# Setup of a fused AdaLN attention and MoE kernel arranged by batch, with filler matmuls in PE's waits

**Profile.** The page is one execution under the profiler, slowest core; times in us unless marked ns, Lnnn a source line. Parts: engine busy times, 40 slices in busy tenths (PEclk is TensorE's granted clock), DMA queues, the critical chain, the costliest instruction groups (busy, mean ns, idle before and its releaser), DMA issues.

```text
span 440.6 us, 8072 instructions
## 1 busy us (share of the span) xinstructions
PE 367.1 (83%) x2552; PEld 321.7 (73%) x2552; DVE 339.0 (77%) x1315; ACT 280.5 (64%) x846; POOL 199.2 (45%) x216
## 2 busy tenths in 40 slices
PE   2768999999999999999999999999747657999200
PEld 0756889998999899899899999888536534787100
DVE  3767798899989989989988998996777775343167
ACT  1438878888887898798888888886410051564103
POOL 4037686853444435444353364265230008777500
PEclk9969999999999999999999999999958859999755
DMA  9896000000000000000000000000079503360053
GB/s 186 256 349 130 0 2 2 1 1 2 1 1 1 2 1 1 1 2 1 1 1 2 0 2 2 0 1 2 1 145 329 103 2 42 48 32 30 0 192 95
DMA packets 35226, 21.74 MB, mean 49 GB/s; under 512 B 16584, under 2 KB 32344, under 8 KB 35056
## 3 DMA queue, kind: packets, MB, share of 16 engines
q1 hardware_dynamic: 31888, 18.32, 16.1%
q0 software_dynamic: 1280, 1.67, 3.9%
q10 hardware_dynamic: 2016, 1.25, 1.0%
HBM read 16.64 MB, written 5.57 MB: 50 GB/s over the span
## 4 chain that ended last, share of the span: by engine, by line
PE 63%; DVE 18%; DMA 7%; ACT 3%; issue 3%; POOL 3%; SPq 3%; POOLq 0%; ACTq 0%; DVEq 0%
PE banks L814 15%; PE banks L816 14%; PE banks L815 14%; PE banks L855 8%; PE banks L1056 4%; DMA mod<-mod_dram 2%; DVE S L1223 2%; DVE kT L1228 2%; PE banks L990 2%; DMA y_got<-ye_dram 1%; DVE u_r L1228 1%; DVE pT L1228 1%; SPq L419 1%; POOL S L536 1%; DMA wmod_sb<-in_L_wmod_dram 1%
## 5 line engine op out<-in xcount | busy, mean ns | idle before, releaser
L536 POOL TENSOR_TENSOR S<-S,rowinv 128x512 f32<-128x512 f32 x64 | 93.9, 1468 | 127.7 <-DVE rowinv L1250 127.6
L640 ACT ACTIVATE S<-S,rowmin 128x128 f32<-128x128 f32 (+1 forms) x256 | 113.6, 447 | 34.9 <-DVE rowmin L1223 34.9
L1223 DVE CUSTOM_DVE_ANT_0 S<-banks,bias_sb 128x128 f32<-128x128 f32 (+1 forms) x256 | 76.0, 352 | 17.3 <-PE banks L816 17.2
L1228 DVE TENSOR_TENSOR pT<-banks,pT 128x512 fp32r<-128x512 f32 x96 | 65.7, 684 | 6.3 <-ACT pT L653 5.9
L855 PE MATMUL banks<-ident,S 128*128 128x128 f32 x384 | 57.7, 273 | 3.4 <-DVE pT L1228 2.6
L653 ACT ACTIVATE pT<-banks 128x512 fp32r<-128x512 f32 x96 | 56.1, 585 | 3.3 <-PE banks L855 3.3
L640 ACT ACTIVATION_READ_ACCUMULATOR S<-S,rowmin 128x1 f32 x256 | 49.0, 191 | 0.0
L855 PEld LDWEIGHTS banks<-ident,S 128*128 128x128 f32 x384 | 44.1, 140 | 4.9 <-DVE pT L1228 3.6
L1228 DVE TENSOR_TENSOR kT<-banks,kT 128x512 fp32r<-128x512 f32 x64 | 43.0, 687 | 5.1 <-ACT kT L683 4.5
L683 ACT ACTIVATE kT<-banks 128x512 fp32r<-128x512 f32 x64 | 37.3, 597 | 13.3 <-PE banks L816 10.2
L1228 DVE TENSOR_TENSOR u_r<-banks,u_r 128x512 fp32r<-128x512 f32 x64 | 43.5, 679 | 3.0 <-ACT u_r L665 3.0
(11 more groups left out here) (270 smaller groups left out, 872.4 us busy)
## 6 DMA issues: line engine op xcount, KB each, us to landing
mod<-mod_dram SPq DMA_DIRECT2D x1, 2304.0 KB, 10.5
bias_sb<-band_dram SPq DMA_DIRECT2D x1, 2048.0 KB, 10.3
y_got<-in_L_ffn_W_dram SPq DMA_DIRECT2D x1, 2048.0 KB, 15.6
ye_dram<-zeros SPq DMA_DIRECT2D x1, 1024.0 KB, 13.9
h_dram<-hn SPq DMA_DIRECT2D x1, 1024.0 KB, 8.8
ye_dram<-hn SPq DMA_DIRECT2D x1, 1024.0 KB, 11.4
y_got<-ye_dram ACTq DMA_DIRECT2D x2, 512.0 KB, 6.3
xr<-in_L_attn_x_dram SPq DMA_DIRECT2D x1, 896.0 KB, 8.3
```

Source lines behind the costliest of these rows:

```text
L536: t_(part, part, rowinv[:, r, HG * k:HG * k + HG].unsqueeze(2) .to_broadcast([P, HG, hi - lo]), op=ALU.mult).then_inc(normed, 1)
L640: nc.scalar.activation(part, part, ACT.Exp, scale=-1.0, bias=rowmin[:, r, k:k + 1], accum_out=rowsum[:, r, k:k + 1]).then_inc(expd, 1)
L1223: v.tensor_tensor_reduce(out=dst, in0=src, in1=row, scale=-1.0, scalar=3e38, op0=ALU.add, op1=ALU.min, accum_out=rowmin[:, r, col:col + 1] ...
L1228: return v.tensor_tensor(dst, src, high.bitcast(f32), op=ALU.subtract)
```

**Starting point.**

- median of 3 runs: 441.89 us (441.37 to 441.9)
- profiled execution: time, span: 442.3 us, 440.6 us
- PE, PEld busy: 367.1 us (83%), 321.7 us (73%)
- DVE, ACT, POOL busy: 339.0 us (77%), 280.5 us (64%), 199.2 us (45%)
- mean granted clock of TensorE: 0.93 of full

**Computes.**

```python
mod = (_silu(c) @ wmod).reshape(8, 6, 1, -1)
sa, ca, ga, sb, cb, gb = (mod[:, k] for k in range(6))
ga = (2 * (ga >= 0) - 1) * jnp.maximum(jnp.abs(ga), 0.25)   # gb likewise
h = _layernorm(x, axis=-1) * (1 + ca) + sa
# attention: scores = q k^T / 8 + bias[rel. distance], causal, softmax, @ v, @ Wp + bp
x = x + ga * attention(h, Wq, Wk, Wv, Wp, bp, rel_table)
h = _layernorm(x, axis=-1) * (1 + cb) + sb
x = x + gb * moe(h)        # top 2 of 8 experts, capacity 320, layer norm with gamma, beta
```

**Change tried.**

- The statistics and the reciprocal root are made first for batches 0 and 1 (four tiles), whose x comes in one load on ACT's queue; the other twelve tiles follow: eight behind batch 0's transposed input, four in step 1, their aggregates at the end of step 1 and their root in single operations in steps 2 and 3.
- ACT instead of DVE copies the modulation rows out of PSUM. Batch 0's scale and shift are spread over the partitions by a PE matmul with a row of ones, and DVE applies them from PSUM; the other batches' still go through DRAM.
- The bias band is made by Pool. The bias is loaded in four parts, one for each group of heads, each with a semaphore of its own; Wv is loaded before modulation is stored.
- Weight groups come in the order 0, 1, 2, 4, 5, 3, and groups 6 and 7 move into step 0. Each of Wq and Wk has its own semaphore.
- `keep_busy` matmuls of constants (512 columns, bf16) are put between PE's setup work: 2, 3, 2 and 5 of them.
- Pool makes batch 1's input in step 0 and the input of batches 2 to 7 in steps 5, 9, ..., 25 (before: in steps 1 to 6); the wait for the modulation of batches 2 to 7 moves to step 4.
- h_r, hTq and kT no longer share memory with the setup's buffers.

```diff
+        h_r = sb("h_r", [P, 2, 2, TPB, C], f32r, attn)
+        hTq = sb("hTq", [P, 2, 2, T], f32r, attn)
+        kT = sb("kT", [P, 2, 2, HG, T], f32r, attn)
         start = ExitStack()
...
-        TRANSPOSES, G_IN_STEP = (0, 1, 2, 3, 8, 9), ((), (8, 9), (10, 11, 12), (13,))
+        TRANSPOSES, G_IN_STEP = (0, 1, 2, 3, 8, 9), ((6, 7), (8, 9), (10, 11, 12), (13,))
+        W_ORDER = (0, 1, 2, 4, 5, 3, 6, 7, 8, 9, 10, 11, 12, 13)
+        MOD_BANK = 3
...
-            sp.dma_start(xr[:, TPB:, :], x_tiles[:, TPB:, :]).then_inc(ld_x, 16)
-
+            sp.dma_start(xr[:, 2 * TPB:, :], x_tiles[:, 2 * TPB:, :]).then_inc(ld_x, 16)
+            def bias_of(g):
+                sp.dma_start(bias_sb[:, HG * g:HG * g + HG, :],
+                             bass.AP(band_dram.tensor, HG * g * BAND, [[1, P], [BAND, HG], [1, T]])).then_inc(ld_bias[g], 16)
+            sp.wait_ge(band_made, 1)
+            sp.dma_start(band_dram, band[:, :]).then_inc(st_band, 16)
+            sp.dma_start(wv[:, :, :], Wv.rearrange("h c d -> c h d")).then_inc(ld_wp, 16)
             sp.wait_ge(modrow_made, 1)
             sp.dma_start(mod_dram, modrow[:, :, :].rearrange("b a n -> b (a n)")).then_inc(st_mod, 16)
-            sp.wait_ge(band_made, 1)
-            sp.dma_start(band_dram, band[:, :]).then_inc(st_band, 16)
+            sp.wait_ge(st_band, 16)
+            bias_of(0)
             sp.wait_ge(st_mod, 16)
             sp.dma_start(mod[:, 0:2, :, :].rearrange("p b a n -> p b (a n)"), mod_dram[0:2, :].partition_broadcast(P)
                          ).then_inc(ld_mod0, 16)
-            sp.wait_ge(st_band, 16)
-            sp.dma_start(bias_sb[:, :, :], bass.AP(band_dram.tensor, 0, [[1, P], [BAND, H], [1, T]])
-                         ).then_inc(ld_bias, 16)
-            sp.dma_start(wv[:, :, :], Wv.rearrange("h c d -> c h d")).then_inc(ld_wp, 16)
             sp.dma_start(wp_sb[:, :, :], Wp.rearrange("(g p) n -> p g n", p=P)).then_inc(ld_wp, 16)
+            for g in range(1, NHG):
+                bias_of(g)
...
             def step(m, at, w):
-                if at == 0:
-                    pool.wait_ge(stats_made, 1)
-                    pool.wait_ge(ld_mod0, 16)
-                if at == 1:
+                if at == NHG:
                     pool.wait_ge(ld_modr, 16)
+                    pool.wait_ge(stats_made, 2)
...
-                if at < B - 1:
-                    input_of(at + 1)
-                if at == B - 1:
+                if at == 0:
+                    pool.wait_ge(stats_made, 1)
+                    pool.wait_ge(ld_mod0, 16)
+                    input_of(1)
+                if at % NHG == 1 and 1 <= w_at(at) < B - 1:
+                    input_of(w + 1)
+                if at == NHG * B - NHG + 1:
                     nc.gpsimd.memset(hn[:, NT:, :], 0.0).then_inc(hn_chain, 4)
...
-            act.dma_start(xr[:, 0:TPB, :], x[0].rearrange("(t p) n -> p t n", p=P)).then_inc(ld_x0, 16)
+            act.dma_start(xr[:, 0:2 * TPB, :], x[0:2].rearrange("b (t p) n -> p (b t) n", p=P)).then_inc(ld_x0, 16)
...
-            for q in range(8):
+            act.wait_ge(mod_ready, 2)
+            rows = modrow[:, :, :].rearrange("b a n -> b (a n)")
+            nc.scalar.activation(rows[:, 0:512], banks[0:B, 0, :], ACT.Copy).then_inc(rows_copied, 1)
+            nc.scalar.activation(rows[:, 512:MODS * C], banks[0:B, 1, 0:MODS * C - 512], ACT.Copy).then_inc(rows_copied, 1)
+            for q in W_ORDER[0:6]:
                 weights_out(q)
...
+            def keep_busy(bank, times, columns=512):
+                for _ in range(times):
+                    mm(banks[:, bank, 0:columns], ones_bf[:, :], keep_on[:, 0:columns], start=True, stop=True)
...
-            for q in range(8):
+            keep_busy(HT0, 2)
+            for q in W_ORDER[0:2]:
                 weights(q)
-
+            keep_busy(HT0, 3)
+            pe.wait_ge(scales_made, 1)
+            pe.wait_ge(one_made, 1)
+            mm(banks[:, MOD_BANK, 0:2 * C], one_row[:, :], modrow[0:1, SA:CA + 1, :].rearrange("b a n -> b (a n)"),
+               start=True, stop=True).then_inc(mod_spread, 1)
+            weights(W_ORDER[2])
+            keep_busy(HT0, 2)
             pe.wait_ge(hcur_made, 1)
             for t in range(TPB):
                 last = tr(banks[:, HT0, t * P:(t + 1) * P], hn[:, t, :], ident[:, :])
             last.then_inc(hT_ready, 1)
+            for q in W_ORDER[3:6]:
+                weights(q)
+            keep_busy(MOD_BANK, 5)
...
+                    if at == 2:
+                        pe.wait_ge(wt_low, 4)
...
                     if at == 0:
-                        pe.wait_ge(wt_low, 4)
+                        pe.wait_ge(wt_low, 2)
...
+            own, rest = slice(0, 2 * TPB), slice(2 * TPB, NT)
             dve.wait_ge(ld_x0, 16)
-            dve.wait_ge(ld_x, 16)
-            for t in range(NT):
-                last = v.bn_stats(stats[:, t, :], xr[:, t, :])
-            link(last)
-            for t in range(NT):
-                last = v.bn_aggr(mv[:, t, :], stats[:, t, :])
-            link(last)
+            link(spreads(own))
+            link(moments(own))
...
+            dve.wait_ge(rows_copied, 2)
+            v.tensor_scalar(scales, scales, 1.0, None, op0=ALU.add).then_inc(scales_made, 1)
+            dve.wait_ge(hn0_made, 1)
+            dve.wait_ge(mod_spread, 1)
+            link(v.tensor_tensor(hn[:, 0:TPB, :], hn[:, 0:TPB, :], spread(CA), op=ALU.mult))
+            v.tensor_tensor(hn[:, 0:TPB, :], hn[:, 0:TPB, :], spread(SA), op=ALU.add).then_inc(hcur_made, 1)
...
+            dve.wait_ge(ld_x, 16)
+            spreads(slice(rest.start, NT - 4)).then_inc(spread_made, 1)
+            for q in (4, 5):
+                weight_low(q)
...
+                if at in (2, 3) and place in PLACES[at]:
+                    ln1(PLACES[at][place])
...
+                if at == 1:
+                    spreads(slice(NT - 4, NT)).then_inc(spread_made, 1)
...
+                if at == 0:
+                    for q in (6, 7):
+                        weight_low(q)
+                if at == 1:
+                    dve.wait_ge(spread_made, 2)
+                    moments(rest).then_inc(ln1_dve, 1)
```

More of the change, by code:

```diff
@@ L169, in adaln_attention_moe_kernel @@
         wv = sb("wv", [P, H, D], f32, start)
+        one_row = sb("one_row", [1, P], f32, start)
         start.close()
-        h_r = sb("h_r", [P, 2, 2, TPB, C], f32r, attn)
-        hTq = sb("hTq", [P, 2, 2, T], f32r, attn)
-        kT = sb("kT", [P, 2, 2, HG, T], f32r, attn)
         u_r = sb("u_r", [P, 2, 2, HG, T], f32r, attn)
@@ L214, in adaln_attention_moe_kernel @@
         ld_x0 = sem("ld_x0")
-        ld_x, ld_w, ld_wp, ld_c, ld_mod, ld_tab, ld_small, ld_bias, st_band = (
-            sem(n) for n in ("ld_x", "ld_w", "ld_wp", "ld_c", "ld_mod", "ld_tab", "ld_small",
-                             "ld_bias", "st_band"))
+        ld_x, ld_wq, ld_wk, ld_wp, ld_c, ld_mod, ld_tab, ld_small, st_band = (
+            sem(n) for n in ("ld_x", "ld_wq", "ld_wk", "ld_wp", "ld_c", "ld_mod", "ld_tab", "ld_small", "st_band"))
+        ld_bias = [sem(f"ld_bias{g}") for g in range(NHG)]
+        one_made, band_part, scales_made, mod_spread, hn0_made, spread_made, ln1_dve, rows_copied = (
+            sem(n) for n in ("one_made", "band_part", "scales_made", "mod_spread", "hn0_made", "spread_made", "ln1_dve", "rows_copied"))
         ld_w1, ld_w2, ld_b2 = sem("ld_w1"), sem("ld_w2"), sem("ld_b2")
@@ L401, in _ @@
             sp.dma_start(wmod_sb[:, :], wmod).then_inc(ld_mod, 16)
-            sp.dma_start(wqk[:, 0, :, :], Wq.rearrange("h c d -> c h d")).then_inc(ld_w, 16)
-            sp.dma_start(wqk[:, 1, :, :], Wk.rearrange("h c d -> c h d")).then_inc(ld_w, 16)
+            sp.dma_start(wqk[:, 0, :, :], Wq.rearrange("h c d -> c h d")).then_inc(ld_wq, 16)
+            sp.dma_start(wqk[:, 1, :, :], Wk.rearrange("h c d -> c h d")).then_inc(ld_wk, 16)
             x_tiles = x.rearrange("b (t p) n -> p (b t) n", p=P)
-            sp.dma_start(xr[:, TPB:, :], x_tiles[:, TPB:, :]).then_inc(ld_x, 16)
+            sp.dma_start(xr[:, 2 * TPB:, :], x_tiles[:, 2 * TPB:, :]).then_inc(ld_x, 16)
[5 more added lines that the diff above has]
+            sp.dma_start(wv[:, :, :], Wv.rearrange("h c d -> c h d")).then_inc(ld_wp, 16)
             sp.wait_ge(modrow_made, 1)
             sp.dma_start(mod_dram, modrow[:, :, :].rearrange("b a n -> b (a n)")).then_inc(st_mod, 16)
-            sp.wait_ge(band_made, 1)
-            sp.dma_start(band_dram, band[:, :]).then_inc(st_band, 16)
+            sp.wait_ge(st_band, 16)
+            bias_of(0)
             sp.wait_ge(st_mod, 16)
@@ L463, in _ @@
                                     ).then_inc(id_made, 1)
+            nc.gpsimd.memset(one_row[:, :], 1.0).then_inc(one_made, 1)
             nc.gpsimd.memset(zeros[:, :], 0.0).then_inc(zero_set, 1)
@@ L489, in _ @@
             t_ = nc.gpsimd.tensor_tensor
+            far = T - REL - 1
+            pool.wait_ge(ld_tab, 32)
```

(78 more changed lines are left out.)

**Outcome.** The kernel now needs 1.8% more time.

The changed kernel takes 449.64 us (median of 4 runs, 448.75 to 452.61) against 441.89 us before: a ratio of 1.0175, 95% interval 1.0145 to 1.0205. It is 7.75 us slower. The profiled execution took 449.22 us, with a span of 447.5 us against 440.6.

A forecast was written before the change was run, and what follows sets the result against it. PE was taken as the limit. Setup -6.2, clock -1, Pool's wait -0.8, weight products +1.3 and DVE's moved work +0.7 summed to -6.0 us: 435.8 us, range 432.8 to 439.0.

The forecast's parts named there:

- what setup gives back should reach the end: After setup: PE is later busy 8.00 of 8.00 us, so time saved in setup should shorten the whole kernel.
- The setup's gain: Batch 0's setup: normalized rows near 10.5 us, PE's first product about 19.8 us instead of 26.04, gain 6.2 us.
- the twelve fillers: PE's queue before batch 0's first product: twelve filler matmuls of about 0.23 us each, 2.8 us.
- the last wait: PE's queue before batch 0's first product: waits counted at roughly 1 us.
- the four transposed groups: PE's queue after the modulation products end at 8.83 us: four transposed groups, 3.67 us.
- the two weight products: PE's queue before batch 0's first product: two of the four weight products that took 4.93 us, 2.5 us.
- The clock: In 26 to 30 us: the clock of 0.50 should go, counted as a gain of 1 us.
- Weight products and DVE's moved work: Step 0: two weight products (2.5 us), half hidden, 1.3 us; steps 1 to 3: DVE's statistics and root, 0.7 us.
- Pool's wait for modulation: Later batches' modulation: Pool no longer holds PE for it, a gain of 0.8 us.
- The slower case: Steps 2 and 3: bias or Wp several microseconds late, longer DVE queue holding PE; near 443.5 us, chance slower 0.03.

**Why the prediction was wrong.**

**The main cause.** The forecast was 435.8 us, a gain of 6.0; measured was 449.64 us, a loss of 7.75. The prediction never priced the new places of the later inputs on Pool. Making one input in each of steps 5, 9, ..., 25 puts four operations (3.01 us) ahead of the pair that makes x2, the second layer norm's input, in steps 10, 14, 18, 22 and 26 (behind the input of step 5 there is no such pair yet). DVE's queue waits up to 2.6 us for x2, PE runs out of pT, the transposed scores, and a batch takes 36.86 us instead of 34.82. Five times this is 10.2 us (10.5 by the start times at steps 9 and 26). The kernel before with these places alone took 452.86 us against 443.32, a ratio over all runs of 1.0234 or 10.4 us; the changed kernel with the inputs one step earlier took 439.98 us, a ratio of 0.9934 instead of 1.0175. Taking the input operations out of the early steps gave little back: the kernel before with the new places alone starts step 2's normalization 2.6 us earlier than the kernel before, but step 4's only 0.5 us and step 9's 0.7 us earlier.

**The step that failed: "what setup gives back should reach the end".** It was argued from PE busy 8.00 of 8.00 us in a stretch from 66 to 74 us, where no layer norm of attention's output runs yet. Before, PE was as full in 100 to 200 us, with the norm in, because DVE and Pool kept pace. The change touched Pool's order in those very steps, and PE's busy time in 100 to 200 us fell from 99.49 to 93.93 us. What the runs showed in its place: PE passed the gain on only while DVE and Pool kept pace, and 10.5 us were lost between steps 9 and 26.

**The setup's gain: right.** Expected were batch 0's normalized rows near 10.5 us and the first product near 19.8 us, a gain of 6.2 us. DVE's normalization ended at 10.36 us, and the product came at 19.08 us, a gain of 6.96. That the sum came this close is in part luck, as its terms were off both ways: counted from start to start, the twelve fillers took 3.75 us instead of 2.8 and the last wait 1.28 instead of 1, but the four transposed groups 2.7 instead of 3.67 and the two weight products 1.6 instead of 2.5.

**The clock: right in kind.** The clock of 0.50 in 26 to 30 us was to go, worth 1 us. It is 1.00 from the start to 100 us in the changed kernel's trace. What that was worth by itself was not measured. With the inputs one step earlier and without the twelve filler matmuls, the clock was 0.50 from 14 to 26 us and the kernel 1.01 us slower than with them, with overlapping ranges.

**Weight products and DVE's moved work: too small.** Counted were 1.3 us for two weight groups moved into step 0, and 0.7 us for statistics and root in steps 1 to 3. The lead shrank from 6.98 us in step 2 to 3.35 us in step 3, by 3.6 us. With the root of the last twelve tiles left out, both times with the inputs one step earlier, the kernel took 438.23 us against 439.98, so the root costs about 1.75 us, in which a lower clock in 38 to 42 us with the root (0.50 against 1.00) may have a part. Against the changed kernel's trace, where the clock was 1.00 as well, step 3's last transposes come 2.3 us earlier without the root. One of its 13 operations took 1.55 us instead of 0.17. Without the root the lead still shrinks by 2.1 us between steps 2 and 3 (7.80 to 5.68), and that part was not taken apart.

**Pool's wait for modulation: gone as forecast, but worth nothing.** It was counted as 0.8 us. PE's wait for Pool in step 3 is gone, but PE then waits 1.5 us at the same place for DVE's low part of G_r, so PE gained nothing there.

**The slower case as it was put: not what happened.** It had bias or Wp landing late and a longer DVE queue in steps 2 and 3, near 443.5 us. PE waited once, 1.25 us, for Wp in step 1, and the kernel still led by 3.35 us behind step 3. With the later inputs one step earlier the change is a small gain, of 2.9 us by the ratio of 0.9934; even its slowest run, 440.48 us, is below the fastest of the kernel before, 441.32.

**What to carry to other kernels.**

When work moves to another place in an engine's queue, write down what stands behind it there and who waits for that: here 3 us of work that PE first read 5 us after it was done (102.97 against 97.97 us) were put ahead of 1.5 us of work that DVE needed at once. A delay that falls on the same spot of every batch is paid once a batch, and how busy an engine is on average says little about it: the same four operations one step earlier, in Pool's idle time, cost nothing that the trace shows.

**What the runs showed of the hardware.**

A small DVE operation can be held until a running Pool operation ends. In the root, the multiply of nwt by itself (128x12, both inputs in SBUF) took 1.55 us instead of 0.17: it began at 32.66 us and ended at 34.21, while Pool's two normalizations of step 2 ran from 31.29 to 34.19. DVE's kT subtraction (128x512), with one input in PSUM, began at 32.05 us beside the same Pool operations and took 0.69 us as always. The same stall of 1.55 us stands in the trace of the kernel with the inputs in steps 4, 8, ..., 24, against Pool's operations that end at 33.38 us. A product of the second layer norm's root (128x2) repeats it in the changed kernel: begun at 105.34 us, it took 0.55 us instead of 0.16 and ended at 105.89, 0.02 us behind Pool's normalization.

The Trainium skill, "SBUF — State Buffer", section "Who interferes with whom", says that a DVE instruction with two SBUF inputs contends with a GpSimd (Pool) instruction that reads SBUF, that one with at most one SBUF input does not (outside the 2-port perf modes), and that the shared pair of ports is an exclusive lock, so that the order of issue decides who blocks. The trace agrees: the stalled operation ended 0.02 us behind Pool's, and the one with a single SBUF input was not held.

The granted clock differed between two kernels with the same work up to step 3. In 34 to 38 us PE was busy 1.57 of 4.00 us in the changed kernel and 1.47 in the one with the inputs moved by one step. The first kept 1.00, the higher of TensorE's two levels (2.4 GHz); the second fell to 0.50, the lower (1.2 GHz), in 38 to 42 us:

```profile
38.00:42.00 4.00, 2.89 (x12) 2.19 (x11) 2.60 (x12) 3.34 (x12) 0.97 (x1) 0.50 0.70 220
```

Its lead over the kernel before was 3.48 us at step 3 (41.02 against 44.50) and 1.89 us at step 4 (51.59 against 53.48), where the changed kernel still had 3.27 us (50.21). From step 3 to step 4 it took 10.57 us; the kernel without the late root, with the inputs in the same places and a clock of 1.00 there, took 9.10. So about 1.5 us of what the setup gains can be lost to the clock behind a PE wait that the fillers do not cover. Each kernel has one trace, so whether the fall comes with the kernel or with the execution is open.
